# Key split of an attention and expert kernel: one PSUM copy first, then the three-part split from SBUF

## The chip, the core and the metric

The kernel runs on 1 core of a Trainium2 chip. The metric is the device time of one execution in microseconds (us); lower is better. The engines are TensorE (PE for matmuls, PEld for weight loads), VectorE (DVE), ScalarE (ACT), GpSimd (POOL) and SyncE (SP, here a queue of DMA issues).

## The reference

For each of 32 batches, `x` has 100 rows and the context 1444 rows, all of width 128. With 16 heads of width 8:

```python
q = layernorm(x) @ wq.T;  k = ctx @ wk.T;  v = ctx @ wv.T
x = x + softmax(q k^T * 8**-0.5) v @ wo.T + bo
# then, with y = layernorm(x), for the expert e = argmax(y @ centroids.T) of each row:
x = x + y + relu((norm(y) * g[e] + b[e]) @ W1[e] + b1[e]) @ W2[e] + b2[e]
```

Everything is float32. The kernel multiplies q and k as sums of bfloat16 parts: a value is cut into three bfloat16 numbers (part 0 is the value rounded, part 1 the rounded rest, part 2 what is left), and six of their products are stacked in one matmul of 96 rows.

## The kernel before

**The attention phase.** A rolled loop runs over the batches, two per turn, with some batches at each end written out. Batch b holds 16 units of scores. For a unit TensorE makes six matmuls of keys against queries into three PSUM banks (`scores`, line 1047), ScalarE takes the exponential of the three banks (line 493), and TensorE multiplies the result with the values (`weigh`, line 1066). TensorE's order is written by hand in its `batch`: it makes the scores of two units, which lie two units ahead, and then weighs two units. Between these, at places called slots, it makes small jobs for other batches: V0, V1, V2 (values of batch b+1, line 1004), K0, K1, K2 (keys of batch b+2 in chunks of 482, 482 and 480 columns, line 985), O (output projection of batch b-1, line 1013), T and Q (transpose of the normed x and queries of batch b+2, lines 991 and 996), R0, R1, R2 (transpose, logits and ranks of the rows of batch b-1, lines 1020, 1025, 1031 and 1032). K0 stands at slot 3, K1 at 5, K2 at 7, O at 8.5, T at 10 and Q at 11: K2 lies behind the weighing of units 6 and 7, O behind the scores made just after, T behind the scores of the pair after that.

**The auxiliary bank.** All these jobs write PSUM bank 7 in turn. TensorE waits at each for the semaphore `aux_free`, by which VectorE says that it has finished with the job before; VectorE waits for `aux_ps`, by which TensorE says that a job is made. T waits also for `x_norm`. Only in the first batch's preparation do K0 to K2 have banks of their own.

**VectorE's order** in a batch is written out too: copy out the attention result (line 639), copy V0, V1, V2 (line 624, 631) with the picking of sums between, the reciprocal (line 656), `split_keys` of K0, `divide` (line 662), statistics of x (558), `split_keys` of K1, `query_variance` (563), `split_keys` of K2, `query_norm` (569), `add_bias` (576), `residual` (668, which reads O and frees the bank), `take_xT` (580), and so on to the rows' placing (718).

**`split_keys`** (lines 598 to 618) handles one chunk with four instructions. Line 608 casts PSUM to part 0, line 613 subtracts part 0 from PSUM into `krest` (float32) and frees the bank, line 616 casts `krest` to part 1, line 617 takes the greatest magnitude of part 0. GpSimd's `last_part` (line 301) then makes part 2 from `krest` and part 1. Each of the three chunks has its own `krest[j]`, used again one batch later; `k_split` counts what GpSimd has made. GpSimd's order for a batch is `last_part` of K0 and K1, `query_norm` (x_var at line 307 and a power at 309), `last_part` of K2, then the rows of batch b-1. When all three are made, SP issues six DMAs that spread the parts into the operand buffer (line 419), once the scores of the batch that used this buffer are done.

**After the attention**, tiles of 128 rows go through their experts (lines 940 to 975 and 1210 to 1261), which the diff does not touch.

Of the kernel before, what the change touches and what calls it, by code (L numbers as in the profile page):

```python
# [22 lines left out]
ALU = mybir.AluOpType  # L23
# [15 lines left out]
KC = len(KCH)  # L39
# [83 lines left out]
def build(nc, x, ctxT, wqT, wkT, wvT, woT, wox, sides, bo, centT, pack, w2, b2, ident, rank, headmask, lower, ids, first_row,  # L123
          prefix, tile_row, pad_row, out):
    with ExitStack() as stack:
# [3 lines left out]
        def sems(names):  # L129
            return [stack.enter_context(nc.semaphore(n)) for n in names.split()]  # L130
# [75 lines left out]
        krest = [cut([D, KCH[0][1]]) for _ in range(KC)]  # L206
# [37 lines left out]
        aux_ps, aux_free, v_part = sems("aux_ps aux_free v_part")  # L244
        x_chain, x_var_in, x_std, x_norm, q_chain, q_split = sems(
            "x_chain x_var_in x_std x_norm q_chain q_split")
        k_steps, k_split, kmax_done = sems("k_steps k_split kmax_done")
# [34 lines left out]
        def _(pool):  # L282
# [14 lines left out]
            def last_part(kb, par, j):  # L297

                m0, mn = KCH[j]
                pool.wait_ge(k_steps, kb * 2 * KC + 2 * j + 2)  # L300
                nc.gpsimd.tensor_tensor(kparts[par][:, 2, m0:m0 + mn], krest[j][:, 0:mn],  # L301
                                        kparts[par][:, 1, m0:m0 + mn], ALU.subtract).then_inc(k_split, 1)

# [31 lines left out]
            def prepare(kb, par):  # L335
                last_part(kb, par, 0)
                last_part(kb, par, 1)
                query_norm(kb)
                last_part(kb, par, 2)
# [202 lines left out]
        def _(dve):  # L542
# [55 lines left out]
            def split_keys(kb, par, j, n, reused, bank=AUX_BANK):  # L598

                m0, mn = KCH[j]  # L600
                kp = ps[:, bank, 0:mn]
                parts = kparts[par]
                dve.wait_ge(aux_ps, n + 1)
                if reused is not None and j == 0:

                    dve.wait_ge(ks_loaded[par], reused * len(TERMS) * 16)
                    dve.wait_ge(kmax_done, kb * KC)
                nc.vector.tensor_copy(parts[:, 0, m0:m0 + mn], kp).then_inc(k_steps, 1)  # L608
                dve.wait_ge(k_steps, kb * 2 * KC + 2 * j + 1)
                if not isinstance(kb, int) or kb:  # L610

                    dve.wait_ge(k_split, kb * KC - (KC - 1 - j))
                nc.vector.tensor_tensor(krest[j][:, 0:mn], kp, parts[:, 0, m0:m0 + mn], ALU.subtract)\  # L613
                    .then_inc(aux_free, 1)
                dve.wait_ge(aux_free, n + 1)
                nc.vector.tensor_copy(parts[:, 1, m0:m0 + mn], krest[j][:, 0:mn]).then_inc(k_steps, 1)  # L616
                nc.vector.tensor_reduce(kmax[:, j, bass.ds(kb, 1)], parts[:, 0, m0:m0 + mn], AX.X, ALU.max,  # L617
                                        apply_absolute_value=True).then_inc(kmax_done, 1)
# [119 lines left out]
            def batch(b, half, par, kind):  # L738
# [21 lines left out]
                if keys:  # L760
                    split_keys(b + 2, par, 0, job(b, "K0", kind), half + 1)
# [3 lines left out]
                if keys:  # L765
                    xlink = query_stats(b + 2, b + 2)
                    split_keys(b + 2, par, 1, job(b, "K1", kind), half + 1)
                    query_variance()
                    split_keys(b + 2, par, 2, job(b, "K2", kind), half + 1)
                    query_norm(b + 2, b + 2)  # L770
                    add_bias(b + 2, b + 2, xlink)
# [545 lines left out]
```

## Time and profile before

| | |
|---|---|
| median of 3 runs | 1035.54 us (1035.34 to 1036.17) |
| profiled execution | 1035.79 us |
| its span, first to last instruction | 1033.9 us |
| mean granted TensorE clock | 0.967 of full speed |
| share of the span busy | PE 89%, DVE 65%, PEld 63%, ACT 59%, POOL 27% |

In the 40 slices of the page, PE is busy over 90% from the third slice to the 34th, at the full granted clock. Of the chain that ended last, PE has 39%, DVE 36%, time in which an engine waited for nothing that the profile shows 11%, POOL 7% and SP's queue 4%. A share says how long an engine is busy; the chain says which work was waited for.

### The profile page before, as it was taken

The page shows a single profiled execution, that of the slowest core. Times are in us where ns is not written, and L with a number is a line of the kernel's source. Part 1 is how long each engine was busy: PE and PEld are TensorE (multiplying, and loading weights), DVE is VectorE, ACT ScalarE, POOL GpSimd, SP SyncE. Part 2 cuts the span into 40 slices and gives each one's busy share as a digit, 9 for nine tenths or more (in the row PEclk, how much of TensorE's full clock was granted, in tenths as well). Part 3 has the DMA queues.
Part 4 walks back from the last instruction along what each step waited for, and adds up shares of the span by engine and source line. Part 5 has one row for each costly group of instructions (what it writes and reads, how often), then busy time and mean ns, then how long its engine had stood idle before and what let it go on. Part 6 is the DMA issues. An engine that isn't in the chain of part 4 may idle for free.

```text
span 1033.9 us, 31254 instructions
## 1 busy us (share of the span) xinstructions
PE 915.6 (89%) x11171; PEld 652.3 (63%) x11172; DVE 668.6 (65%) x1794; ACT 609.7 (59%) x642; POOL 278.5 (27%) x462
## 2 busy tenths in 40 slices
PE   3799999999999999999999999999999999954993
PEld 2466666666666666666666666666666666634883
DVE  5367777777777777777777777777777777442331
ACT  0456666666666666666666666666666666731551
POOL 2112222222222222222222222222222222121664
PEclk8799999999999999999999999999999999975997
DMA  6577444445555554455444444555555444223771
GB/s 174 128 177 224 113 109 110 110 106 121 124 124 124 124 124 106 114 123 118 112 108 111 109 108 110 124 124 124 124 124 121 110 114 97 69 66 105 218 203 39
DMA packets 81105, 126.01 MB, mean 122 GB/s; under 512 B 35170, under 2 KB 46637, under 8 KB 80940
## 3 DMA queue, kind: packets, MB, share of 16 engines
q1 hardware_dynamic: 76204, 117.27, 47.6%
q0 software_dynamic: 3136, 5.08, 1.8%
q10 hardware_dynamic: 1728, 3.18, 1.1%
q8 instruction: 22, 0.36, 0.2%
q14 instruction: 15, 0.12, 0.0%
HBM read 41.37 MB, written 8.68 MB: 48 GB/s over the span
## 4 chain that ended last, share of the span: by engine, by line
PE 39%; DVE 36%; issue 11%; POOL 7%; SPq 4%; DVEq 2%; DMA 2%; POOLq 0%; ACT 0%; ACTq 0%
PE ps L1066 14%; PE ps L1047 8%; PE ps L1004 6%; DVE arena L613 6%; DVE arena L608 6%; PE ps L985 4%; DVE arena L656 4%; POOL out_x L381 3%; DVE arena L652 3%; DVE arena L662 2%; PE ps L1013 2%; DVE arena L651 2%; DVE kmax L617 2%; POOL r_rstd L315 2%; SPq L423 1%
## 5 line engine op out<-in xcount | busy, mean ns | idle before, releaser
L493 ACT ACTIVATE arena<-ps 128x1200 f32<-128x1200 f32 x512 | 571.8, 1169 | 338.1 <-PE ps L1047 337.9
L1047 PE MATMUL ps<-arena 96*128 96x200 bf16 x3072 | 309.9, 251 | 11.3 <-DMA arena<-arena 10.6
L1047 PEld LDWEIGHTS ps<-arena 96*128 96x128 bf16 x3072 | 265.2, 99 | 84.6 <-issue 63.7
L1066 PE MATMUL ps<-arena 128*17 128x200 f32 x6144 | 316.0, 338 | 0.0
L301 POOL TENSOR_TENSOR arena<-arena 128x482 bf16<-128x482 f32 (+1 forms) x96 | 105.9, 1103 | 419.4 <-DVE arena L616 419.4
L1066 PEld LDWEIGHTS ps<-arena 128*17 128x17 f32 x6144 | 155.3, 97 | 92.0 <-issue 21.6
L985 PE MATMUL ps<-arena,wk_s 128*128 128x482 f32 (+1 forms) x192 | 104.9, 631 | 13.8 <-DVE arena L613 7.6
L624 DVE COPY arena<-ps 128x512 f32<-128x512 f32 (+1 forms) x96 | 62.3, 649 | 78.4 <-PE ps L1004 74.9
L1004 PE MATMUL ps<-wv_s,arena 128*128 128x128 f32 (+1 forms) x768 | 111.0, 285 | 0.0
L1004 PEld LDWEIGHTS ps<-wv_s,arena 128*128 128x128 f32 (+1 forms) x768 | 91.8, 187 | 14.7 <-DVE arena L624 10.4
L608 DVE CAST arena<-ps 128x482 bf16<-128x482 f32 (+1 forms) x96 | 63.2, 659 | 35.9 <-PE ps L985 21.2
L523 ACT ACTIVATE arena<-ps,arena 128x128 f32<-128x128 f32 x128 | 36.6, 368 | 66.0 <-PE ps L1224 65.9
L613 DVE TENSOR_TENSOR arena<-ps,arena 128x482 f32<-128x482 f32 (+1 forms) x96 | 63.3, 659 | 8.4
L332 POOL DMA_INDIRECT y_dram<-row,slot_i x32 | 34.0, 1061 | 109.7 <-DVE slot_i L717 106.2
L617 DVE TENSOR_REDUCE kmax<-arena 128x482 bf16 (+3 forms) x96 | 62.1, 647 | 0.0
L985 PEld LDWEIGHTS ps<-arena,wk_s 128*128 128x128 f32 x192 | 29.8, 194 | 48.0 <-DVE arena L613 29.9
L656 DVE RECIPROCAL arena<-arena 128x200 f32<-128x200 f32 x32 | 44.3, 1385 | 0.1
L616 DVE CAST arena<-arena 128x482 bf16<-128x482 f32 (+1 forms) x96 | 39.6, 413 | 3.3
L1224 PE MATMUL ps<-arena 128*128 128x128 f32 x256 | 36.4, 288 | 3.7 <-DVE arena L944 3.5
L381 POOL DMA_INDIRECT out_x<-arena x32 | 31.7, 992 | 27.5 <-POOL arena L378 26.7
L1238 PE MATMUL ps<-w_s,arena 128*128 x256 | 35.6, 284 | 2.5 <-ACT arena L523 2.4
L1013 PE MATMUL ps<-wox_s,arena 128*100 128x128 f32 x128 | 22.1, 296 | 16.9 <-DVE arena L613 11.9
(108 smaller groups left out, 691.8 us busy)
## 6 DMA issues: line engine op xcount, KB each, us to landing
arena<-arena SPq DMA_DIRECT2D x192, 361.0 KB, 6.8
arena<-in_ctxT SPq DMA_DIRECT2D x32, 722.0 KB, 4.1
arena<-arena SPq DMA_DIRECT2D x384, 12.5 KB
arena<-in_pack SPq DMA_DIRECT2D x20, 259.0 KB, 2.7
arena<-y_dram SPq DMA_DIRECT2D x32, 128.5 KB, 2.8
arena<-in_pack ACTq DMA_DIRECT2D x12, 259.0 KB, 3.4
y_dram<-pad_s SPq DMA_DIRECT2D x8, 385.5 KB, 5.0
w_s<-in_w SPq DMA_DIRECT2D x1, 2048.0 KB, 8.4
```

Source lines behind the costliest of these rows:

```text
L301: nc.gpsimd.tensor_tensor(kparts[par][:, 2, m0:m0 + mn], krest[j][:, 0:mn], kparts[par][:, 1, m0:m0 + mn], ALU.subtract).then_inc(k_split, 1)
L381: nc.gpsimd.indirect_dma_start(out.rearrange("b n d -> (b n) d"), bass.IndirectOffsetOnAxis(ap=y_t[j][:, 2 * D:2 * D + 1].bitcast(I32), ax ...
L493: nc.scalar.activation(probs[u % PSLOTS], ps[:, r:r + UB, 0:4 * N], ACT.Exp, scale=SCALE)\
L608: nc.vector.tensor_copy(parts[:, 0, m0:m0 + mn], kp).then_inc(k_steps, 1)
L613: nc.vector.tensor_tensor(krest[j][:, 0:mn], kp, parts[:, 0, m0:m0 + mn], ALU.subtract)\
L617: nc.vector.tensor_reduce(kmax[:, j, bass.ds(kb, 1)], parts[:, 0, m0:m0 + mn], AX.X, ALU.max, apply_absolute_value=True).then_inc(kmax_don ...
L624: ins = nc.vector.tensor_copy(va[par][:, t0:t0 + whole, :, 0:VW - 1], ps[:, bank, 0:whole * D].rearrange("m (t p d) -> m t p d", t=whole, ...
L656: link(nc.vector.reciprocal(s_pick, s_pick))
L985: nc.tensor.matmul(ps[:, bank, 0:mn], wk_s[:, :], ctx_s[par][:, m0:m0 + mn], start=True, stop=True)\
L1004: last = nc.tensor.matmul(ps[0:mn, bank, k * D:(k + 1) * D], ctx_s[par][:, t * P:t * P + mn], wv_s[:, :], start=True, stop=True)
L1047: last = nc.tensor.matmul(ps[:, UB * (u % 2) + k, i * 2 * N:(i + 1) * 2 * N], ks[par][:, p, t * P:(t + 1) * P], qs[par][:, p, :], start=Tr ...
L1066: last = nc.tensor.matmul(ps[q:q + VW, O_BANK, c:c + 2 * N], va[par][:, t, p, :], probs[u % PSLOTS][:, k, i * 2 * N:(i + 1) * 2 * N], star ...
```

## The change

In `split_keys` a chunk is first copied from PSUM to `krest` in float32, and this copy frees the bank. The cast to part 0 and the subtraction read `krest` in SBUF, and the subtraction writes over it. The cast to part 1 and the reduction are as before. The wait for GpSimd's use of `krest` one batch before (`k_split`) now stands ahead of the copy. The semaphore `k_steps` counts three steps a chunk where it counted two, and GpSimd's wait follows.

```diff
             def last_part(kb, par, j):
                 m0, mn = KCH[j]
-                pool.wait_ge(k_steps, kb * 2 * KC + 2 * j + 2)
+                pool.wait_ge(k_steps, kb * 3 * KC + 3 * j + 3)
...
-                nc.vector.tensor_copy(parts[:, 0, m0:m0 + mn], kp).then_inc(k_steps, 1)
-                dve.wait_ge(k_steps, kb * 2 * KC + 2 * j + 1)
                 if not isinstance(kb, int) or kb:
                     dve.wait_ge(k_split, kb * KC - (KC - 1 - j))
-                nc.vector.tensor_tensor(krest[j][:, 0:mn], kp, parts[:, 0, m0:m0 + mn], ALU.subtract)\
-                    .then_inc(aux_free, 1)
+                nc.vector.tensor_copy(krest[j][:, 0:mn], kp).then_inc(aux_free, 1)
                 dve.wait_ge(aux_free, n + 1)
+                nc.vector.tensor_copy(parts[:, 0, m0:m0 + mn], krest[j][:, 0:mn]).then_inc(k_steps, 1)
+                dve.wait_ge(k_steps, kb * 3 * KC + 3 * j + 1)
+                nc.vector.tensor_tensor(krest[j][:, 0:mn], krest[j][:, 0:mn], parts[:, 0, m0:m0 + mn], ALU.subtract)\
+                    .then_inc(k_steps, 1)
+                dve.wait_ge(k_steps, kb * 3 * KC + 3 * j + 2)
                 nc.vector.tensor_copy(parts[:, 1, m0:m0 + mn], krest[j][:, 0:mn]).then_inc(k_steps, 1)
```

## Rows read from the trace of the kernel before

**Rows 1.** Page: busy us of each engine, share of the span, instructions.

```profile
PE 915.6 (89%) x11171; PEld 652.3 (63%) x11172; DVE 668.6 (65%) x1794; ACT 609.7 (59%) x642; POOL 278.5 (27%) x462
```

**Rows 2.** Windows: one period of the loop; length, busy us (x instructions), clock, DMA.

```profile
479.80:507.41 27.61, 26.08 (x332) 18.21 (x332) 19.98 (x54) 17.84 (x17) 7.14 (x12) 1.00 0.50 116
```

**Rows 3.** Chain of waits, window 484 to 513: start us, us, what.

```profile
493.88 0.67 DVE arena L608
...
498.30 0.67 DVE arena L613
...
500.82 0.67 DVE arena L613
...
501.53 0.68 PE ps L1013 x4
...
504.50 0.10 PE ps L991
```

**Rows 4.** Timeline, 494 to 508: start us, us, engine, line, operation [idle before].

```profile
494.34 1.23 PE L1066 MATMUL ps<-arena 128*17 128x200 f32 x24
...
495.49 1.07 PE L985 MATMUL ps<-arena,wk_s 128*128 128x482 f32 x2
...
497.53 1.23 PE L1066 MATMUL ps<-arena 128*17 128x200 f32 x24
...
499.01 1.07 PE L985 MATMUL ps<-arena,wk_s 128*128 128x480 f32 x2 [0.26 <-DVE arena L613]
...
499.49 1.10 POOL L301 TENSOR_TENSOR arena<-arena 128x482 bf16<-128x482 f32 x1 [2.52 <-DVE arena L616]
...
499.93 1.19 PE L1047 MATMUL ps<-arena 96*128 96x200 bf16 x12
...
500.12 0.66 DVE L608 CAST arena<-ps 128x480 bf16<-128x480 f32 x1
...
500.81 0.57 POOL L309 TENSOR_TENSOR x_rstd<-x_var,half_s 100x1 f32<-100x1 f32 x1
...
501.53 0.68 PE L1013 MATMUL ps<-wox_s,arena 128*100 128x128 f32 x4 [0.41 <-DVE arena L613]
...
502.00 1.11 POOL L301 TENSOR_TENSOR arena<-arena 128x480 bf16<-128x480 f32 x1 [0.62 <-DVE arena L616]
...
502.40 0.79 DVE L569 TENSOR_SCALAR xn<-x_s,x_mv,x_rstd 100x128 f32 x1
...
503.29 1.20 PE L1047 MATMUL ps<-arena 96*128 96x200 bf16 x12
503.75 0.29 DVE L668 TENSOR_TENSOR x_s<-x_s,ps 100x128 f32<-100x128 f32 x1 [0.23 <-DVE x_s L576]
...
504.33 0.25 PE L991 MATMUL ps<-ident_s,xn 100*128 100x100 f32 x1
...
507.19 5.46 SPq L419 DMA_DIRECT2D arena<-arena  x6
```

**Rows 5.** Timeline of VectorE, near 835: the same instruction, twelve periods later.

```profile
835.22 0.29 DVE L668 TENSOR_TENSOR x_s<-x_s,ps 100x128 f32<-100x128 f32 x1 [0.23 <-DVE x_s L576]
```

**Rows 6.** Groups of instructions by form: count, busy us, mean ns, idle before.

```profile
L624 DVE COPY arena<-ps 128x512 f32<-128x512 f32 x64 | 44.4, 693 | 72.9 <-PE ps L1004 72.9
...
L613 DVE TENSOR_TENSOR arena<-ps,arena 128x482 f32<-128x482 f32 x64 | 42.2, 660 | 7.3
...
L616 DVE CAST arena<-arena 128x482 bf16<-128x482 f32 x64 | 26.5, 414 | 2.2
...
L681 DVE TENSOR_SCALAR y_s<-x_s,r_mv,r_rstd 100x128 f32<-100x128 f32 x32 | 11.1, 347 | 33.7 <-POOL r_rstd L315 33.7
...
L596 DVE TENSOR_TENSOR arena<-qrest,arena 128x100 bf16<-128x100 f32 x32 | 8.4, 263 | 1.1
...
L593 DVE TENSOR_TENSOR qrest<-ps,arena 128x100 f32<-128x100 f32 x32 | 8.4, 261 | 1.1
```

**Rows 7.** Timeline of the start, 13 to 15 us.

```profile
13.39 0.57 POOL L309 TENSOR_TENSOR x_rstd<-x_var,half_s 100x1 f32<-100x1 f32 x1
13.85 0.41 DVE L616 CAST arena<-arena 128x480 bf16<-128x480 f32 x1
```

## The prediction

> **What bounds the kernel now.** I read the page first: TensorE is busy for 89% of the span and VectorE for 65% [rows 1]. That seems to say that TensorE is the bound and VectorE has room. The windows view of one period of the loop sharpens it: a batch takes 27.61 us, in which PE is busy 26.08 and DVE 19.98 [rows 2]. So DVE idles 7.6 us a batch. The question is where.
>
> The chain of waits of that period answers it [rows 3]. The reader is to see DVE in it from the cast of K0 (493.88) to the subtraction of K1 (498.30), then again at the subtraction of K2 (500.82). Only then does TensorE carry it: O at 501.53, on to T at 504.50. So in the stage of the keys DVE sets the pace; its idle time lies elsewhere in the period. The timeline shows the same from TensorE's side [rows 4]. A job after a weighing starts 1.15 us after the weighing when nothing holds it (494.34 to K1 at 495.49); K2 starts 1.48 after (497.53 to 499.01), so 0.33 is lost waiting for K1's subtraction. A job after scores starts 1.04 after them (503.29 to T at 504.33); O starts 1.60 after (499.93 to 501.53), so 0.56 is lost waiting for K2's subtraction. These two waits, 0.89 us a batch, are all that an earlier release of the bank in this stage could give back.
>
> The stage looks alike in all middle batches: the residual, line 668, stands at 503.75 and at 835.22 [rows 4, 5], 331.47 us apart, which is 12 periods of 27.62.
>
> **The change, part by part.** Per chunk DVE did cast from PSUM, subtract from PSUM, cast from SBUF, reduce. It now does copy from PSUM, cast from SBUF, subtract in SBUF, cast from SBUF, reduce.
>
> The copy of 482 columns from PSUM in float32: 693 ns for 512 columns [rows 6], less 30 columns at the slope between the subtractions of 482 and of 100 columns, (660-261)/382 = 1.04 ns [rows 6], is 0.66 us. It takes the place of the cast from PSUM at 0.66 [rows 4]. The new cast reads and writes the same types from the same buffers as line 616: 0.414 us [rows 6]. The subtraction now reads both operands from SBUF. No row has that at 482 columns, but at 100 it takes 263 ns (line 596) against 261 with one operand in PSUM (line 593) [rows 6], so I keep 0.66. Its bounds are 0.41 (as fast as the cast of the same size) and 0.66 plus a stall at GpSimd, priced below. One instruction more also means one gap more: 2.2 us over 64 at line 616 [rows 6], 0.03 us. Sum: 0.41 + 0.03 = 0.45 us of DVE time per chunk, 1.34 per batch. By the lower bound of the subtraction it would be 0.20 and 0.60.
>
> The wait for `k_split` moves ahead of the copy. What stands behind it on DVE is the whole split, and TensorE waits for that; but GpSimd's third part of the same chunk was made one batch before, as K1's at 499.49 and K2's at 502.00 were [rows 4], some 25 us ahead. I price it at nothing; the register work of the wait moves with it and is paid once either way. On GpSimd no instruction is added, and its wait counts the same last cast. SP's six DMAs of the keys wait for all three third parts. The last ends at 503.11 and would end 1.34 later, at 504.45; SP issues them at 507.19 [rows 4], because the buffer is in use until then. So this delay is hidden in the loop.
>
> Now the walk through the period, with times as they stand in the trace [rows 4]. K0's copy ends where its first cast ended, so K0's bank is free 0.7 us earlier, which nobody uses: K1 was not late. K0's split ends 0.45 later and so K1's copy starts 0.45 later. It ends near 498.62, where the subtraction ended at 498.96 before. That is just in time for K2 at 498.68, and the 0.33 of TensorE's wait is gone. But K2's copy can't start on TensorE's word alone: DVE reaches it 0.90 late, at 501.02 instead of 500.12. It ends at 501.68, against 501.48 for the subtraction that freed the bank until now. O starts near 501.73 instead of 501.53. TensorE's gain at K2 is therefore spent by the time of O, and O is 0.20 late.
>
> Behind K2's copy DVE still has cast, subtract, cast, reduce, norm, bias and residual. The residual ends at 504.04 now and 1.34 later after the change, 505.38. T needs the bank that it frees. T's own place on TensorE is 504.33; by DVE alone it could have started at 504.04 plus 0.05 for the signal and 0.08 from weight load to matmul, 504.17. So the slack is 0.16, and T is late by 1.34 - 0.16 = 1.18 us. What follows (the transposed x, the rows' statistics, GpSimd's power, the query split, R0) hangs on DVE behind T and moves by the same 1.18, and so does the next batch. The idle time of DVE in that part consists of waits for TensorE and GpSimd that move along with it.
>
> There are 29 batches whose keys are split in this pattern. The other three key splits are the two preparations and the first batch. There the chain also runs through GpSimd and SP's DMAs, and slack differs: each is worth between one chunk's 0.45, if only the last chunk is on the path, and 1.34. I take 0.9, as an estimate. Sum: 29 x 1.18 + 3 x 0.9 = 34.2 + 2.7 = 36.9 us. The profiled execution took 1035.79 us (its span 1033.9 and 1.9 around it), which gives 1072.7; the median of the runs is 0.25 below it. I forecast **1072.4 us**.
>
> **A lock between DVE and GpSimd** could add to this. DVE's norm at line 569 takes 0.79 us, where the same kind at line 681 takes 0.347 [rows 4, 6]. It runs beside GpSimd's third part of K2 (502.00 to 503.11) and ends 0.08 after it, so it was held until about 502.84, some 0.27 before the end of GpSimd's record. The subtraction at 500.82, one operand in PSUM, ran beside GpSimd's power (500.81 to 501.38) and took 0.67 [rows 3, 4]: not held. After the change, K2's first cast falls at about 501.7, and the power, 0.9 later as well, at 501.71. Bounds for the stall: nothing, since at the start a cast of this kind began 0.11 before the end of such a power and still took 0.41 [rows 7]; and at most the power's 0.57, or 0.30 if its lock too ends 0.27 before its record. I take nothing for the forecast, because a power of one column has almost nothing to read, and keep 0.30 to 0.57 as a rival.
>
> The Trainium skill, "SBUF — State Buffer", section "Who interferes with whom", says that a VectorE copy or cast in a two-port mode, and a VectorE instruction with two SBUF inputs beside a GpSimd instruction that reads SBUF, take a port pair exclusively, and that the second to issue blocks until the first has finished. By that rule the new cast and the new subtraction are both open to a stall that the old PSUM forms were not, and the full 0.57 per batch would be paid. The norm at 569 agrees with it; the cast at 13.85 does not bear out a hold of the power's whole record.
>
> **The rivals.**
> - *The port stall.* K2's new cast is held by GpSimd's power in each loop batch: 29 x 0.30 to 29 x 0.57 is 9 to 17 us more, 1081 to 1089 us. For it: the stretched norm. Against it: rows 7. Chance 0.18.
> - *The bank was the bound (the other side).* If DVE had real room before T, the two waits of TensorE (0.33 and 0.56) would go and nothing would come: 29 x 0.89 = 26 us less, 1010 us. It decides if K2's copy can end before O's free place, 1.04 after the scores at about 499.6, so by 500.6. As K2's cast now only begins at 500.12, DVE would have to be 0.2 earlier than today, and it gets 0.9 later. For it: 7.6 us of idle DVE time, and waits that name the freed bank. Chance 0.05.
> - *Absorbed.* The added time falls into DVE's idle time and the gain at the bank doesn't count: 1035.5 us. It would need a slack at T of 1.34; the rows show 0.16. Chance 0.04.
> - *Half of it.* The subtraction in SBUF runs as fast as the cast: 0.20 a chunk, 0.60 - 0.16 = 0.44 a batch, 29 x 0.44 + 1 = 14 us, 1049 us. Against it: 263 against 261 ns. Chance 0.03.
>
> **How the numbers follow.** The forecast's own case has 0.70, with 1065 to 1079 us around it: the slack at T between 0 and 0.35, the three early splits between 0.45 and 1.34. The range of 8 in 10 runs from 1062 to 1086, which adds the greater part of the port stall and leaves out the absorbed, halved and faster cases. A measurement of this kernel tells a change of about 0.2% from none. Slower by more than that: 0.70 + 0.18 + 0.03 = 0.91. Within: 0.04. Faster: 0.05.
>
> **What would show it.** In the profile after: the copy near 0.66, both casts 0.41 and the subtraction 0.66 us at 482 columns; DVE busy about 43 us more in all (96 x 0.45); a period near 28.8 us; the wait before K2 gone; O still waiting, now on the copy, by about 1 us against its free place; T waiting for DVE in the loop, where it does not now. The later part of the period, from T to the next batch's V0, should have kept its length. A first cast of K2 above 0.45 us shows the port stall. I am wrong if T still starts 1.04 after its scores, or if the period is at or under 27.6.

## The result

The changed kernel takes 1071.68 us (median of 4 runs, 1070.42 to 1073.84) against 1035.44 us for the kernel before (4 runs). The ratio is 1.0351, 95% interval 1.0333 to 1.0369: slower by 3.5%. The profiled execution took 1072.09 us with a span of 1070.2; that is 36.3 us more than the profiled execution of before on both counts.

The page of the kernel after, busy us of each engine, answers [rows 1]:

```profile
PE 926.4 (87%) x11171; PEld 656.0 (61%) x11172; DVE 703.7 (66%) x1890; ACT 609.9 (57%) x642; POOL 280.8 (26%) x462
```

VectorE is busy 35.1 us longer, in 96 instructions more. The 96 new casts of 0.41 us are 39.5. The copies take 1.1 less than the casts from PSUM whose place they take, the norm takes 0.7 less, and 2.2 us more of VectorE's records overlap and are counted once. TensorE has the same instructions, in a longer span. The groups by form answer [rows 6], and the last row is the power of GpSimd that the prediction weighed:

```profile
L615 DVE TENSOR_TENSOR arena<-arena 128x482 f32<-128x482 f32 x64 | 42.3, 661 | 2.2
L611 DVE COPY arena<-ps 128x482 f32<-128x482 f32 x64 | 42.1, 659 | 35.7 <-issue 14.5 <-DVE arena L658 11.8 <-DVE x_stats L558 6.0
...
L613 DVE CAST arena<-arena 128x482 bf16<-128x482 f32 x64 | 26.5, 414 | 2.2
...
L309 POOL TENSOR_TENSOR x_rstd<-x_var,half_s 100x1 f32<-100x1 f32 x32 | 21.0, 658 | 2.5
```

Copy, cast and subtraction have the durations forecast (0.66, 0.41, 0.66). Timeline of the key stage of the kernel after, which answers [rows 4] (start us, us, engine, line, operation [idle before]):

```profile
512.87 1.39 DVE L658 RECIPROCAL arena<-arena 128x200 f32<-128x200 f32 x1
...
518.25 1.22 PE L1068 MATMUL ps<-arena 128*17 128x200 f32 x24
...
519.47 1.07 PE L987 MATMUL ps<-arena,wk_s 128*128 128x480 f32 x2
...
520.38 1.19 PE L1049 MATMUL ps<-arena 96*128 96x200 bf16 x12
...
520.92 0.65 DVE L619 TENSOR_REDUCE kmax<-arena 128x482 bf16 x1
...
521.57 0.62 DVE L611 COPY arena<-ps 128x480 f32<-128x480 f32 x1
...
522.23 0.41 DVE L613 CAST arena<-arena 128x480 bf16<-128x480 f32 x1
522.25 0.68 PE L1015 MATMUL ps<-wox_s,arena 128*100 128x128 f32 x4 [0.68 <-DVE arena L611]
522.40 0.66 POOL L309 TENSOR_TENSOR x_rstd<-x_var,half_s 100x1 f32<-100x1 f32 x1
522.67 0.66 DVE L615 TENSOR_TENSOR arena<-arena 128x480 f32<-128x480 f32 x1
...
524.02 1.20 PE L1049 MATMUL ps<-arena 96*128 96x200 bf16 x12
...
525.59 0.29 DVE L670 TENSOR_TENSOR x_s<-x_s,ps 100x128 f32<-100x128 f32 x1 [0.23 <-DVE x_s L576]
...
526.00 0.30 PE L993 MATMUL ps<-ident_s,xn 100*128 100x100 f32 x1 [0.78 <-DVE x_s L670]
```

The reader is to see three things. K2 now starts 1.22 us behind the weighing (518.25 to 519.47), where it took 1.48: the early release does that, all but 0.07 us of the wait. O starts 1.87 behind the scores (520.38 to 522.25), where it took 1.60: VectorE comes to the copy too late. And T, which waited for nothing but its turn, starts 1.98 behind its scores (524.02 to 526.00) instead of 1.04, and waits for the residual.

The chain of waits of this period, window 512 to 541, answers [rows 3] and no longer leaves VectorE between K0 and T:

```profile
519.89 0.67 DVE arena L615
...
520.92 0.65 DVE kmax L619
...
521.65 0.55 DVE arena L611
522.23 0.42 DVE arena L613
522.67 0.67 DVE arena L615
...
523.70 0.64 DVE kmax L619
...
525.59 0.30 DVE x_s L670
...
526.00 0.31 PE ps L993
```

**Where the 36.3 us lie**, by the start of the reciprocal ahead of each key stage (line 656, after: 658): up to the first, 77.77 and 81.71 us, +3.9; the 28 periods from it, +30.8 (27.62 us became 28.64 and 28.78 in turn, 28.71 on average, after two first ones of 29.02 and 28.84); the last batch with keys +0.45; the two without +0.05; the rest of the span +1.0.

### The profile page after: what moved, and what is told of

Same layout as the page of the kernel before. It is cut to its first block, busy times and chain, and to the rows that moved or that the text cites. A ratio compares the mean times of both kernels' runs of the same rounds, so it can differ in the third digit from the quotient of the medians.

```text
span 1070.2 us, 31430 instructions
## 1 busy us (share of the span) xinstructions
PE 926.4 (87%) x11171; PEld 656.0 (61%) x11172; DVE 703.7 (66%) x1890; ACT 609.9 (57%) x642; POOL 280.8 (26%) x462
## 4 chain that ended last, share of the span: by engine, by line
DVE 46%; PE 28%; issue 13%; POOL 6%; SPq 2%; DVEq 2%; DMA 1%; POOLq 0%; ACT 0%; ACTq 0%
PE ps L1068 11%; PE ps L1006 6%; DVE arena L615 6%; DVE arena L611 5%; DVE kmax L619 5%; PE ps L1049 5%; DVE arena L658 4%; DVE arena L613 4%; POOL out_x L381 3%; DVE arena L654 2%; DVE arena L664 2%; DVE xn L569 2%; DVE arena L653 2%; POOL r_rstd L315 2%; POOL arena L378 1%
## 5 line engine op out<-in xcount | busy, mean ns | idle before, releaser
L626 DVE COPY arena<-ps 128x512 f32<-128x512 f32 (+1 forms) x96 | 62.2, 648 | 81.9 <-PE ps L1006 78.4
L611 DVE COPY arena<-ps 128x482 f32<-128x482 f32 (+1 forms) x96 | 62.2, 648 | 35.7 <-issue 14.5
L615 DVE TENSOR_TENSOR arena<-arena 128x482 f32<-128x482 f32 (+1 forms) x96 | 63.4, 660 | 3.3
L613 DVE CAST arena<-arena 128x482 bf16<-128x482 f32 (+1 forms) x96 | 39.6, 413 | 3.3
L618 DVE CAST arena<-arena 128x482 bf16<-128x482 f32 (+1 forms) x96 | 39.5, 412 | 3.3
L993 PE MATMUL ps<-ident_s,xn 100*128 100x100 f32 x32 | 9.7, 303 | 34.2 <-DVE x_s L670 22.5
```

The lines of the kernel that those rows point to most:

```text
L611: nc.vector.tensor_copy(krest[j][:, 0:mn], kp).then_inc(aux_free, 1)
L613: nc.vector.tensor_copy(parts[:, 0, m0:m0 + mn], krest[j][:, 0:mn]).then_inc(k_steps, 1)
L615: nc.vector.tensor_tensor(krest[j][:, 0:mn], krest[j][:, 0:mn], parts[:, 0, m0:m0 + mn], ALU.subtract)\
L626: ins = nc.vector.tensor_copy(va[par][:, t0:t0 + whole, :, 0:VW - 1], ps[:, bank, 0:whole * D].rearrange("m (t p d) -> m t p d", t=whole, ...
```

## The experiments

The medians of before in the three series were 1036.0, 1035.8 and 1038.2 us, so the ratios compare better than the medians. "Period" is that of the loop once it runs evenly. "Start" is the time of the first reciprocal, of which more below.

| kernel | us | ratio to before (95%) | period, us | start |
|---|---|---|---|---|
| before | 1035.4 | 1 | 27.62 | 77.8 |
| after | 1071.7 | 1.035 (1.033 to 1.037) | 28.71 | 81.7 |
| dead cast | 1071.1 | 1.035 (1.032 to 1.037) | 28.65 | 81.9 |
| no subtraction | 1015.4 | 0.981 (0.978 to 0.984) | 26.92 | 74.5 |
| K2's rest deferred | 1064.4 | 1.028 (1.026 to 1.030) | 28.33, four of 29.5 | 81.9 |
| divide first | 1027.2 | 0.991 (0.989 to 0.994) | 27.29 | 78.4 |
| reductions moved, old split | 1027.2 | 0.992 (0.988 to 0.995) | 27.31 | 75.1 |
| reductions moved, new split | 1035.6 | 1.000 (0.999 to 1.002) | 27.41 | 82.1 |
| reordered | 1011.9 | 0.977 (0.973 to 0.980) | 26.59 | 81.2 |
| reordered, reductions moved | 1011.4 | 0.977 (0.973 to 0.981) | 26.60 | 80.1 |
| the same, third part late | 1001.6 | 0.966 (0.964 to 0.967) | 26.19 | 80.2 |
| third part late, reductions in place | 1001.4 | 0.964 (0.962 to 0.966) | 26.18 | 82.2 |
| third part late, old split | 1013.9 | 0.977 (0.975 to 0.979) | 26.78 | 75.8 |

**Dead cast.** The added VectorE time without the early release:

```diff
...
+                nc.vector.tensor_copy(parts[:, 2, m0:m0 + mn], krest[j][:, 0:mn]).then_inc(k_steps, 1)
+                dve.wait_ge(k_steps, kb * 3 * KC + 3 * j + 2)
                 nc.vector.tensor_copy(parts[:, 1, m0:m0 + mn], krest[j][:, 0:mn]).then_inc(k_steps, 1)
```

> The kernel before, with one cast more per chunk (krest into the place of part 2, which GpSimd overwrites), put behind the release of the bank, with the waits of the kernel after. It has after's VectorE time and before's late release. Theory A (VectorE's time between the reciprocal and the residual sets the pace, the release does not): the period comes near 28.7 us as in after, total 1070 to 1075 us, although K2 and O are made later. Theory B (the early release is worth something that the added cast merely outweighs): up to 0.33 + 0.56 us a batch more than after, 28.9 to 29.6 us, total 1078 to 1098.

Its period is 28.65 us and its time that of after. TensorE's waits are those of the late release, as the timeline of this kernel shows:

```profile
518.93 1.07 PE L987 MATMUL ps<-arena,wk_s 128*128 128x480 f32 x2 [0.70 <-DVE arena L613]
...
521.71 0.68 PE L1015 MATMUL ps<-wox_s,arena 128*100 128x128 f32 x4 [0.67 <-DVE arena L613]
```

Yet T comes no later: 13.15 us behind the reciprocal, against 13.13 in after. So theory B falls. In this order of the work the early release is worth nothing, and the VectorE time ahead of the residual is what counts.

**No subtraction.** The early release with less VectorE time than before. The subtraction is left out, so the parts are not the right ones:

```diff
...
-                dve.wait_ge(k_steps, kb * 3 * KC + 3 * j + 1)
-                nc.vector.tensor_tensor(krest[j][:, 0:mn], krest[j][:, 0:mn], parts[:, 0, m0:m0 + mn], ALU.subtract)\
-                    .then_inc(k_steps, 1)
-                dve.wait_ge(k_steps, kb * 3 * KC + 3 * j + 2)
+                dve.wait_ge(k_steps, kb * 2 * KC + 2 * j + 1)
```

> The kernel after without the subtraction (part 1 is then the cast of the value itself, so the split is not computed). A chunk costs VectorE 0.69 us less than after and 0.24 less than before, with the early release kept. Theory A: the residual comes 2 to 2.1 us earlier than in after until TensorE's own order sets T; T then stands about 0.7 us ahead of its place in before, period near 26.9 us, total near 1015 us. Theory B (the release is not used, only port stalls or the moved wait cost time): the period stays above 27.6, total 1035 or more.

Measured 26.92 us and 1015.4 us. Theory A holds from the other side too. The period is what bears it out. That the total fits as well is partly luck: the start came 3.3 us earlier than in before and the part behind the last key stage took 4.1 longer, and neither was forecast.

**K2's rest deferred.** Only the copy of K2 stays ahead of the residual; GpSimd makes K2's third part behind the rows' power:

```diff
-                    split_keys(b + 2, par, 2, job(b, "K2", kind), half + 1)
+                    split_keys(b + 2, par, 2, job(b, "K2", kind), half + 1, what="take" if previous else "all")
                     query_norm(b + 2, b + 2)
                     add_bias(b + 2, b + 2, xlink)
...
                     rlink = residual(b - 1, b - 1, job(b, "O", kind))
+                if keys and previous:
+                    split_keys(b + 2, par, 2, job(b, "K2", kind), half + 1, what="part0")
+                    row_variance()
+                    split_keys(b + 2, par, 2, job(b, "K2", kind), half + 1, what="rest")
                 if keys:
                     take_xT(job(b, "T", kind))
```

Here "take" is the copy that frees the bank, "part0" the first cast, and "rest" what is left.

> The kernel after; of K2 only the copy stands before the norm, bias and residual; its cast, subtraction, cast and reduction follow the residual's statistics, and GpSimd makes K2's third part behind the rows' power. The same VectorE instructions, other places. Theory A: the residual comes about 1.4 us earlier and T is free; but the rest of K2 then lies before the transposed x is copied, so some is given back: period near 28.0 us, total near 1052 us. Theory B (added VectorE work costs its time wherever it stands): no change from after, 1072 us.

The direction was right, the size not: 28.33 us and 1064.4 us. T was free. The part given back was larger than reckoned, because the norm of the rows, which took 0.347 us in [rows 6], now ran into GpSimd's third part of K2:

```profile
522.95 1.08 POOL L301 TENSOR_TENSOR arena<-arena 128x480 bf16<-128x480 f32 x1
...
523.21 0.91 DVE L695 TENSOR_SCALAR y_s<-x_s,r_mv,r_rstd 100x128 f32<-100x128 f32 x1
```

Four of the 28 periods took 29.5 us. The windows view of the kernel shows TensorE's granted clock (the last number but two) at 0.50 of full speed in each of them, near 297, 355, 611 and 669 us, and at 1.00 in the others:

```profile
355.00:358.00 3.00, 3.00 (x32) 1.83 (x25) 0.90 (x7) 0.56 (x1) 0.88 (x3) 0.50 1.00 243
```

So some 4.7 us (4 x 1.17) of this total are the clock's and not VectorE's. TensorE had stood idle for 0.47 and 0.83 us just before the first of these dips. It stands so in the periods without one too (0.45 and 0.83), so what sets a dip off stays open.

**Divide first**, on the kernel before:

```diff
+                if previous:
+                    divide(None if values else job(b, "O", kind))
                 if keys:
                     split_keys(b + 2, par, 0, job(b, "K0", kind), half + 1)
-                if previous:
-                    divide(None if values else job(b, "O", kind))
```

> The kernel before with divide (line 662) ahead of the split of K0, so that it no longer runs beside GpSimd's third part of K0. Port theory (the 0.88 us of divide is 0.3 to 0.4 of work and the rest a hold by GpSimd): divide measures 0.35 to 0.4 us; of the 0.5 us won, 0.3 count until TensorE's making of K2 sets the start of its split: period near 27.3 us, total near 1026 us. Rival (divide of 128x200 float32 simply takes 0.88 us): same duration in its new place, K0 later by 0.9, total 1035 to 1040 us.

Group row of divide in the kernel before, then in the kernel with divide first:

```profile
L662 DVE TENSOR_TENSOR arena<-arena 128x200 f32<-128x200 f32 x32 | 28.3, 884 | 0.1
```

```profile
L662 DVE TENSOR_TENSOR arena<-arena 128x200 f32<-128x200 f32 x32 | 11.8, 368 | 1.1
```

So over half a microsecond of that instruction was a hold by GpSimd beside it. The period is 27.29 us, as forecast, 0.33 less.

**The reductions moved** out of the key stage, with the old split and with the new one. This takes 1.9 us of reductions off the stage, and asks whether the early release then begins to pay:

```diff
                 nc.vector.tensor_copy(parts[:, 1, m0:m0 + mn], krest[j][:, 0:mn]).then_inc(k_steps, 1)
+                if not later:
+                    reduce_keys(kb, par, j)
...
+                if kind in ("middle", "late"):
+                    for j in range(2):
+                        reduce_keys(b + 1, other, j)
                 if values:
                     take_values(b + 1, other, 0, job(b, "V0", kind))
+                if kind in ("middle", "late"):
+                    reduce_keys(b + 1, other, 2)
```

> The kernel before with the three reductions of a batch (line 617) moved out of the key stage into the next batch's waits for V0 and V1. It takes 1.9 us of VectorE time from the stage. Theory A: now TensorE's waits for the late release (K2 and O) come out as the bound; O comes about 0.3 us earlier, period near 27.3 us, total near 1026 us. Rival (VectorE's time alone counts): 1.9 us a batch less, total near 985 us.

> The kernel after with the same move of the three reductions. Theory A: O stands at its free place, but the residual is still VectorE's, T about 0.15 us later than in before: period near 27.8 us, total near 1038 us, that is 34 us less than after. Rival (with the reductions away the early release pays, and this is faster than the kernel before with the same move): under 1026 us.

Timeline of the new split with the reductions moved:

```profile
500.84 1.19 PE L1061 MATMUL ps<-arena 96*128 96x200 bf16 x12
...
501.87 0.60 PE L1027 MATMUL ps<-wox_s,arena 128*100 128x128 f32 x4
...
503.57 1.07 DVE L576 TENSOR_TENSOR x_s<-x_s,bo_s 100x128 f32 x1
...
505.29 0.30 PE L1005 MATMUL ps<-ident_s,xn 100*128 100x100 f32 x1 [0.54 <-DVE x_s L677]
```

With the old split the forecast was met (27.31 us). With the new one it missed: 27.41 us, where 27.8 was forecast. O stands 1.03 behind its scores, at its free place, which no kernel with the old split reached. But T still waits for the residual. The move also changed what runs beside GpSimd, in both kernels, and neither forecast counted it: divide now takes 0.36 us and the norm 0.34, and the bias has taken the norm's place (1.07 to 1.09 us, where it took 0.29). The 36 us between the two splits shrink to 8; of these only 28 x 0.10 = 3 are in the loop, and the rest is mostly the start (82.1 against 75.1). So in this order the early release does not pay either.

**Reordered.** K0's copy, divide, K0's rest; K1's copy, variance, K1's rest; K2's copy, norm, bias, residual, then K2's rest as in the deferred kernel, and GpSimd's power of the query norm ahead of the third part of K1. First with the reductions in place, then with them moved:

> The kernel after reordered: copy of K0, divide, rest of K0; copy of K1, variance, rest of K1; copy of K2, norm, bias, residual, then K2's rest around the rows' variance; GpSimd's powers ahead of the third parts. The same instructions as after. Theory A: divide and norm are no longer held by GpSimd (0.35 us each), the residual is off the split: period near 26.9 us, total near 1015 us. Theory B (added VectorE work costs its time wherever it stands): 1060 us or more.

> The reordered kernel and the moved reductions together. Theory A: TensorE's own order is the bound, which is 25.6 us a batch without waits, plus about 0.4 at the ranks: period near 26.0 us, total near 990 us. If the reductions delay the value copies, V0 to V2 wait instead and the period stays above 26.5 us (over 1003 us).

The first came out at 26.59 us and 1011.9 us, 0.3 us a batch better than forecast. It moves several things at once, and no run tells their shares apart. The second missed by 0.6 us a batch: the moved reductions gained nothing. Its timeline:

```profile
491.46 1.10 POOL L301 TENSOR_TENSOR arena<-arena 128x480 bf16<-128x480 f32 x1
491.52 1.13 DVE L702 TENSOR_SCALAR y_s<-x_s,r_mv,r_rstd 100x128 f32<-100x128 f32 x1
492.20 0.47 PE L1031 MATMUL ps<-xnT,wq_s 128*128 128x100 f32 x2
...
493.32 0.26 DVE L597 TENSOR_REDUCE qmax<-ps 128x100 f32 x1 [0.33 <-DVE y_stats L705]
```

TensorE has Q ready at 492.67; VectorE is held in the rows' norm until 492.65 and comes to the query split at 493.32. So the next three kernels let GpSimd make K2's third part one instruction later, behind the addition at line 322 (`between()` makes that third part):

```diff
                 nc.gpsimd.tensor_tensor(rows[par][:, D:2 * D], x1_s[:, :], y_s[:, :], ALU.add).then_inc(z_done, 1)
+                between()
                 pool.wait_ge(y_var_in, b + 1)
...
+                store_rows(b, b, rows_par, before, lambda: last_part(kb, par, 2))
```

> The reordered kernel with the moved reductions, and on GpSimd the third part of K2 behind the addition of the rows (line 322) instead of ahead of it. Hold theory (in the run before, y_s took 1.13 us beside that third part where it takes 0.35 alone, and this set the query split): y_s measures 0.35, the query split starts when TensorE has made Q, R0 stands at its free place 1.04 behind its scores: period near 26.0 us, total near 994 us. Rival (something else behind T sets the period): still 26.6 us, 1011 us.

> The same with the reductions in their old place inside the key stage. If the reductions are covered once the residual no longer waits for the split, this equals the run with them moved: 26.0 us a batch, 994 us. If VectorE's time in the key stage still counts, 26.2 us or more, over 1000 us.

> The order of the first of these three runs, with the split of the kernel before (cast and subtraction from PSUM, the subtraction frees the bank, no copy): 0.45 us less VectorE work per chunk, bank freed 0.69 us later. Theory A (with the work off the path, the early release is worth its 0.55 us at O): O starts 0.5 late, period near 26.5 us, total near 1008 us, slower than the run with the copy. Theory B (less VectorE work still wins): 994 us or less.

Timeline of the first of them:

```profile
485.42 0.35 DVE L702 TENSOR_SCALAR y_s<-x_s,r_mv,r_rstd 100x128 f32<-100x128 f32 x1
...
486.09 0.47 PE L1031 MATMUL ps<-xnT,wq_s 128*128 128x100 f32 x2
...
486.39 1.19 PE L1082 MATMUL ps<-arena 96*128 96x200 bf16 x12
486.80 0.26 DVE L597 TENSOR_REDUCE qmax<-ps 128x100 f32 x1 [0.70 <-PE ps L1031]
...
487.70 0.31 PE L1055 MATMUL ps<-ident_s,y_s 100*128 100x100 f32 x1
```

The norm is back at 0.35 us and the query split waits for TensorE. The period is 26.19 us, not the 26.0 forecast: R0 still stands 1.31 behind its scores (486.39 to 487.70), 0.27 over its free place, because the split of the queries takes that long after Q. (In every other batch it is 1.45, the alternation that the kernel after shows too.) The forecast of 994 us also took no account of a slower start. The reductions are covered in this order: moved or in place, the kernel takes 1001.6 and 1001.4 us.

The last of the three decides about the change itself. With everything else in this order, the old split is the slower one, 0.977 against 0.966 of before, 26.78 us a batch against 26.19. The direction is theory A's; the difference came out at 0.59 us a batch, where 0.5 was forecast, and the totals 5.9 and 7.6 us over their forecasts. O waits, as the timeline shows:

```profile
484.92 1.19 PE L1080 MATMUL ps<-arena 96*128 96x200 bf16 x12
...
486.52 0.68 PE L1046 MATMUL ps<-wox_s,arena 128*100 128x128 f32 x4 [0.41 <-DVE arena L620]
```

That is 1.60 us behind its scores, the same 0.56 too late as in the kernel before; the new split brings it to 1.03. The chain of waits of this kernel runs through that wait, from the making of K2 over the cast and the subtraction to O:

```profile
484.08 1.02 PE ps L1018 x2
...
485.12 0.67 DVE arena L615
...
485.81 0.67 DVE arena L620
...
486.52 0.68 PE ps L1046 x4
```

In both kernels the residual ends 1.69 us ahead of T, and T stands at its own place, 1.04 behind its scores. So VectorE's other work does not set T here, and the difference is the release of the bank. The change that costs 3.5% in the given order gains 1.2% in this one (0.966 over 0.977), although its 0.45 us of VectorE work a chunk are still there.

## Why the prediction was right, and where its steps were off

The forecast was 1072.4 us, the median 1071.68. The mechanism is as forecast: VectorE's work ahead of the residual sets T, and the early release gives nothing. The dead cast shows it alone. Some terms were mis-sized, in both directions, and that the total came within 1 us is luck.

- *Durations and work per chunk.* As forecast, 0.45 us with the gap. VectorE's busy time grew by 35 us, not by 43. The 43 counted gaps, which are not busy time, and took the copy for no shorter than the cast; overlapping instructions are counted once.
- *K2 and O.* K2's wait went, all but 0.07, and O came later: 0.27, where 0.20 was forecast. The gain was spent before it reached anything, as said.
- *K2's own slack, missed.* The prediction took K2's cast at 500.12 [rows 4] as bound by VectorE, and read the chain [rows 3] as VectorE's alone up to 500.82. But the chain of before passes through TensorE between the two subtractions, in the making of K2, which ended at 500.10:

```profile
499.01 1.09 PE ps L985 x2
```

  VectorE had finished K1's reduction by then. These are that reduction and the reciprocal, in the timeline of before:

```profile
492.17 1.38 DVE L656 RECIPROCAL arena<-arena 128x200 f32<-128x200 f32 x1
...
499.32 0.65 DVE L617 TENSOR_REDUCE kmax<-arena 128x482 bf16 x1
```

  In before 0.15 us pass between the end of the reduction (499.97) and K2's cast; in after the copy starts the moment the reduction ends (520.92 + 0.65 = 521.57). So the stage lost 1.34 - 0.15 = 1.19, and with T's slack of 0.16 T should come 1.03 later, not 1.18. It came 0.97 later, measured from the reciprocal (12.16 us in before, 13.13 in after).
- *T's slack.* T starts 0.12 behind the end of the residual (525.88 to 526.00), where 0.13 was reckoned. The slack of 0.16 holds.
- *From T to the next reciprocal.* Said to keep its length. It grew by 0.06 in one batch and by 0.19 in the next of each turn of the loop. The larger one shows as VectorE's sequencer standing 0.13 us longer ahead of the query split (0.45 us idle there against 0.32) without waiting for any engine. What it does then stays open; the dead cast, with as many instructions, has no such alternation. With it the period grew by 1.09 (0.97 and, on average, 0.12), where 1.18 was forecast.
- *The port stall.* Rightly left out of the sum: K2's first cast takes 0.41 us. But the case that the prediction weighed, a cast that comes second, did not arise, as the cast came first (522.23 against 522.40). What came second was the subtraction with both operands in SBUF, 0.27 behind the start of the power (522.67), and it took 0.66: not held. What the prediction did not look for is the other way round. The power itself was held, 0.66 us instead of the 0.57 of [rows 4]. In the reordered kernels it runs beside a cast and a subtraction and takes 1.03 us, as its group row in the first of them shows. In after it has slack, so its hold costs nothing.

```profile
L309 POOL TENSOR_TENSOR x_rstd<-x_var,half_s 100x1 f32<-100x1 f32 x32 | 33.1, 1034 | 2.5
```

- *The early splits and the ends.* 2.7 us were taken for the start; it cost 3.9. The windows view shows why, us 52 to 53 of after and of before:

```profile
52.00:53.00 1.00, 1.00 (x16) 0.39 (x8) 0.55 (x3) 0.72 (x1) 0.00 (x0) 0.50 1.05 280
```

```profile
52.00:53.00 1.00, 1.00 (x13) 0.91 (x11) 0.60 (x1) 0.68 (x1) 0.00 (x0) 1.00 1.02 205
```

  TensorE's granted clock (the last number but two) is 0.50 in after, 1.2 GHz, from about 51.5 to 54.5 us, and a weighing there takes 2.16 us where it takes 1.23. Ahead of it TensorE had stood idle for 2.07 us before T, in before for 1.05. From T to the second scores behind it 5.22 us pass instead of 3.61, so 1.6 us of the 3.9 belong to the clock; 2.3 are left for the splits and for a second dip that both kernels have (0.67 between 70 and 75 us in after, 0.74 between 65 and 70 in before). The last batch with keys gave 0.45 instead of 1.18; why was not tested. The experts' tiles gave 1.0, which was not forecast; its cause was not tested.

The sum: 30.8 + 0.45 in place of 34.2, 3.9 in place of 2.7, 1.0 in place of nothing. The loop was put 3 us too high, and the start and the end together 2 us too low. Of the rivals, *absorbed* fell as T came later, *half of it* as the subtraction took 0.66 us, the port stall as told. *The bank was the bound* fell with the result and the dead cast, and it came true in part once the order was changed.

## What to carry to other kernels

A wait that names a bank or buffer tells who was waited for, not what would help: here the engine that frees the bank was also the one whose total work set the stage, so freeing early by more work only moved the wait behind it. Ask first what that engine has still to do before the next thing that TensorE needs, and put the early release and the deferral of the remaining work in together. Then look which instructions run beside GpSimd: divide and the norm in the kernel before, and the bias or the rows' norm once the order was changed, lasted two to nearly four times their own time.

## What the runs showed of the hardware

- VectorE and GpSimd hold each other. Held by GpSimd's third part, which had started before them: divide 0.88 instead of 0.37 us, the norm 0.79 instead of 0.34, the bias (two inputs in SBUF) 1.07 instead of 0.29, the rows' norm 1.13 instead of 0.35. Held by VectorE's cast and subtraction in SBUF: GpSimd's power of one column 1.03 instead of 0.57. Not held beside the third part: copies and casts of 480 or 482 columns out of PSUM, 0.62 to 0.66 us. The Trainium skill, "SBUF — State Buffer", section "Who interferes with whom", states it as an exclusive lock: whoever issues first has the shared ports for the whole instruction, and the other blocks; a VectorE instruction with two SBUF inputs falls under it beside a GpSimd instruction that reads SBUF. The traces agree on who is held by the third part (0.88 against 0.37 us for divide) and on what out of PSUM is not (0.66 us at most). They differ in two things. The subtraction in after, with both inputs in SBUF, started 0.27 us behind GpSimd's power and took its usual 0.66. And the rows' norm that GpSimd held until 492.56 by its record ended at 492.65; with 0.35 of work of its own it was, as an estimate from these figures, let go some 0.26 us before that record ends.
- A subtraction of 482 columns takes 0.66 us whether its first operand lies in PSUM or in SBUF, while a cast to bfloat16 falls from 0.66 to 0.41 when its source lies in SBUF. A copy out of PSUM thus pays back 0.25 us at each later cast and nothing at a subtraction; here the copy of 0.66 saved one such 0.25.
- The start of the program is not steady between kernels. In the three whose granted clock stays at 1.00 from 50 to 75 us (no subtraction, and the old split with moved reductions in both orders) the first reciprocal comes at 74.5 to 75.8 us. Before has one dip there and 77.8; after, with dips to 0.66 (50 to 55 us) and 0.67 (70 to 75), has 81.7; the dead cast, at 0.50 from 70 to 75, has 81.9. In after TensorE's idle time ahead of the first dip was longer than in before, as shown; no run changed that alone, so the link is argued, not shown.
